# The final gather of a routed layer: a semaphore for each group of eight gathers, and ACT's table set named at the start of the stage

**Trace summary.** One profiled execution on the slowest core, in us unless ns is written; L12 is line 12 of the kernel. 1 busy time (PEld: TensorE's weight loads), 2 busy tenths in 40 slices (PEclk: granted clock), 3 DMA queues, 4 the chain that ended last, 5 costly groups with the idle time before them and its releaser, 6 DMA issues. The chain is left out here.

```text
span 2694.5 us, 40524 instructions
## 1 busy us (share of the span) xinstructions
PE 2118.2 (79%) x14215; PEld 1113.7 (41%) x14232; DVE 1441.3 (53%) x2402; ACT 799.7 (30%) x1243; POOL 655.3 (24%) x418
## 2 busy tenths in 40 slices
PE   4887777699999999958999999447689873889910
PEld 1333222244444444414444444136465543568810
DVE  4888989501111110033699999957555435534434
ACT  4555555322222222242323222001123351212213
POOL 4888888400000000010000000001022300620055
PEclk7999998899999999979999999759888875899965
DMA  5555555300000000002033322236511020159932
GB/s 203 186 177 181 191 189 190 128 0 0 0 0 0 0 0 0 0 27 65 15 99 99 76 70 70 63 111 211 146 17 23 9 95 17 48 164 282 287 84 78
DMA packets 230408, 242.69 MB, mean 90 GB/s; under 512 B 113519, under 2 KB 182320, under 8 KB 230192
## 3 DMA queue, kind: packets, MB, share of 16 engines
q1 hardware_dynamic: 210210, 222.56, 27.4%
q0 software_dynamic: 5632, 12.59, 1.4%
q10 hardware_dynamic: 14478, 6.50, 0.8%
HBM read 177.64 MB, written 51.38 MB: 85 GB/s over the span
## 5 line engine op out<-in xcount | busy, mean ns | idle before, releaser
L408 POOL TENSOR_TENSOR read<-state,crow 128x1024 f32<-128x1024 f32 x128 | 300.6, 2352 | 69.7 <-DVE state L446 69.6
L691 DVE SCALAR_TENSOR_TENSOR X<-p_out,scales,X 128x512 f32 (+1 forms) x16 | 12.0, 750 | 492.6 <-PE p_out L637 492.6
L210 PE MATMUL p_y<-read,centre 128*128 128x512 f32 x512 | 250.7, 607 | 2.3 <-DVE inject L431 1.0
L812 PE MATMUL p_fir<-vs,diag 128*128 128x512 f32 x480 | 217.1, 611 | 44.4 <-DVE acc L1019 44.4
L629 PE MATMUL p_hid<-act,h 128*128 128x512 f32 x512 | 221.6, 594 | 7.5 <-DVE act L685 7.5
L629 PE MATMUL p_hid<-gate,h 128*128 128x512 f32 x512 | 221.0, 593 | 0.0
L321 ACT ACTIVATE decay<-dt,negA 128x512 f32<-128x512 f32 x256 | 175.3, 687 | 143.3 <-DVE state L446 143.0
L827 PE MATMUL p_zc<-X,wconv 128*128 (+1 forms) x384 | 168.4, 598 | 19.7 <-DVE wconv L947 19.4
L921 POOL MEMSET vs<- 128x64 f32 x1 | 0.2, 151 | 685.0 <-POOLq L475 685.0
L446 DVE TENSOR_TENSOR_SCAN state<-decay,state,inject 128x512 f32<-128x512 f32 x128 | 163.3, 1276 | 5.8
L812 PEld LDWEIGHTS p_fir<-vs,diag 128*128 128x128 f32 x480 | 93.2, 196 | 166.3 <-issue 116.8
(11 more groups left out here) (252 smaller groups left out, 3456.5 us busy)
## 6 DMA issues: line engine op xcount, KB each, us to landing
crow<-row_scratch SPq DMA_DIRECT2D x128, 512.0 KB, 3.8
wts<-in_experts SPq DMA_DIRECT2D x96, 384.0 KB, 4.2
scan_in<-record_scratch SPq DMA_DIRECT2D x32, 768.0 KB, 4.3
brow<-row_scratch SPq DMA_DIRECT2D x40, 512.0 KB, 5.0
record_scratch<-rec SPq DMA_DIRECT2D x8, 2560.0 KB, 11.8
slot_scratch<-zeros SPq DMA_DIRECT2D x12, 512.0 KB, 4.9
xin<-slot_scratch SPq DMA_DIRECT2D x96, 64.0 KB, 4.1
result_scratch<-ys ACTq DMA_DIRECT2D x96, 64.0 KB, 3.9
```

What stands on the lines that cost most here:

```text
L210: mm = nc.tensor.matmul(p_y[:, h, :], centre[:, :], read[:, k % READS, half[h]], start=False, stop=(n == NSTATE - 1))
L408: nc.gpsimd.tensor_tensor(read[:, k % READS, :], state[:, k % STATES, :], crow[:, k % CROWS, :], ALU.mult).then_inc(s_read, 1)
L812: mm = nc.tensor.matmul(p_fir[:, h, :], diag[:, j, :], vs[:, e, lo:lo + T], start=(j == 0), stop=(j == PE_TAPS - 1))
```

**Timings so far.**

- time, median of 3 runs: 2701.24 us (2698.84 to 2701.7)
- profiled execution, its own time: 2696.36 us
- profiled execution, span of the profile: 2694.5 us
- first gather of `combine` starts at: 2575.86 us
- last gather starts at: 2675.78 us
- last DVE instruction starts at: 2689.58 us
- POOL busy in L1953, 64 gathers: 71.3 us

**Reference program.**

```python
x = hidden_states.reshape(-1, h)                      # [8192, 128]
shared_out = swiglu(x, shared_gate_w, shared_up_w, shared_down_w)
order = argsort(argmax(x @ gate_w, axis=-1))
d = grouped_mm(silu(g) * u, routed_down_w, tokens_per_expert)   # rows sorted by expert
routed_out = d[argsort(order)]                        # back into token order
x = layernorm(x + shared_out + routed_out)            # eps = 1e-5
```

**Change tried.** Each group of eight gathers gets a semaphore of its own in place of one that counts all 64. POOL no longer waits behind each group; it issues the 64 gathers in one run, and DVE's wait goes to the group's semaphore. ACT's stream begins with a load of the table set `natural_log_exp_and_others`, by name.

```diff
-        s_g, s_eps, s_add, ... = (
-            sem("z_" + n) for n in ("gathered", "eps", "add", ...))
+        s_g = [sem(f"z_gathered{b}") for b in range(B)]
+        s_eps, s_add, ... = (
+            sem("z_" + n) for n in ("eps", "add", ...))
...
             for t in range(NT):
                 pool.indirect_dma_start(out=G[:, t, :], out_offset=None, in_=scratch["results"][:, :],
-                                        in_offset=bass.IndirectOffsetOnAxis(ap=POS[:, t:t + 1], axis=0)).then_inc(s_g, 16)
-                if t % TPB == TPB - 1:
-                    pool.wait_ge(s_g, 16 * (t + 1))
+                                        in_offset=bass.IndirectOffsetOnAxis(ap=POS[:, t:t + 1], axis=0)).then_inc(s_g[t // TPB], 16)
...
         def _(act):
+            nc.scalar.preload_act_table_set(LN_EXP)
             act.wait_ge(s_eps, 1)
...
-                dve.wait_ge(s_g, 16 * TPB * (b + 1))
+                dve.wait_ge(s_g[b], 16 * TPB)
```

More of the change, by code:

```diff
@@ L1942, in combine @@
         cen, sq = sb("cen", [128, 2, TPB, D]), sb("sq_o", [128, 2, TPB, D])
-        s_g, s_eps, s_add, s_sum, s_cen, s_sq, s_var, s_ln, s_rstd, s_done = (
-            sem("z_" + n) for n in ("gathered", "eps", "add", "sum", "cen", "sq", "var", "ln", "rstd", "done"))
+        s_g = [sem(f"z_gathered{b}") for b in range(B)]
+        s_eps, s_add, s_sum, s_cen, s_sq, s_var, s_ln, s_rstd, s_done = (
+            sem("z_" + n) for n in ("eps", "add", "sum", "cen", "sq", "var", "ln", "rstd", "done"))
         s_out = [sem("z_out0"), sem("z_out1")]
```

**Forecast.** The prediction took POOL's issue of the gathers to bound the stage where the change acts. Removed waits, 10.2 us, plus table loads, 2.6 us, made 12.8 us: 2701.2 - 12.8 = 2688.4 us, range 2684 to 2694.

**Effect.** Faster: a run takes 0.63% less time than it did.

The kernel with the change takes 2682.48 us, median of 6 runs (2678.71 to 2684.9). The kernel before, with three more runs beside it, takes 2698.76 us, median of 6 (2695.05 to 2701.7). The ratio is 0.9937, 95% interval 0.9926 to 0.9948: faster by about 17 us, and by more than forecast. The profiled execution took 2683.28 us, with a span of 2681.4 us.

A forecast was written before the change was run, and what follows sets the result against it.

The forecast's parts named there:

- the pace of the stage is POOL's issue: Last stage: POOL's gather issue sets the pace; removing its wait for landings saves 1.46 us in each of seven turns, 10.2 us.
- the two last table loads leave the path: Behind the last landing: two reciprocal roots in series each lose a 1.28 us table load between Ln and Exp, 2.6 us.
- the cost of gathers running beside DVE: Three longer gathers per group, beside DVE's 128x1024 two-input operations, cost about 1.55 us together; taken as unchanged.
- The way to slower that was named: Back-to-back gathers held by DVE's three wide operations, 3.7 us per group for 1.55, about 2703.5 us; slower given 0.02.

**Why the prediction was right in direction and missed its range.**

The main cause of the gain is POOL's wait for a landing at the end of each group of gathers. Before, the next group's first gather started 2.68 to 2.80 us behind the last one's start, after it 1.25 to 1.26 us; over seven turns that is 10.4 us of the 16.5 us by which the stage (from the first gather on, in the profiles) got shorter. A second part is the table load of 1.28 us ahead of each Exp, of which two stood in series at the end, 2.3 us. A third part, 3.9 us, was not forecast: POOL lost less time behind DVE.

**That the pace of the stage is POOL's issue, and the wait 1.46 us of each turn, 10.2 us in all.** Right. The turns lost 10.4 us. With the waits alone removed, and the table loads left in, the stage got 10.5 us shorter (2686.66 us against 2700.24 us, ratio 0.9958, interval 0.9944 to 0.9971).

**That the two last table loads leave the path, 2.6 us, because the LayerNorm stages need one load only.** Right. DVE's wait for the reciprocal root fell from 1.89 to 0.61 us in each group, and the tail, from the last gather's start to the last DVE start, by 2.3 us (two loads of 1.28 us, less 0.25 us by which the last landing came later). With the set named and the waits kept, the stage got 2.66 us shorter (2695.88 us against 2700.24 us, ratio 0.9991, interval 0.9982 to 1.0). The load takes 1.28 us in every row. The Trainium skill, in "ScalarE: Activation LUTs", section "What ACT_TABLE_LOAD costs", gives 1283 ns for the load and about 1380 ns more for a drain at every switch; the first figure agrees with the trace, the second shows nowhere, since DVE's wait shrank by 1.28 us and no more.

**That the cost of gathers running beside DVE stays at 1.55 us in each group.** This is the step that failed: a term that the prediction put at no change, on the ground that DVE does the same work at other moments. It is 0.90 to 0.97 us in groups 4 to 8 of the kernel after, and POOL's busy time in all 64 gathers fell from 71.23 to 67.36 us. Of its three parts only one moved: the gather beside the addition lost 0.86 us before and 0.25 to 0.32 us after, while those beside the centring (0.2 us) and the scaling (about 0.46 us) stayed. The prediction had seen which operations did it and took the cost as a property of the work. It is a property of the phase, the moment of the operation at which the gather starts. A gather that starts between 0.05 and 1.02 us into a two-input operation of DVE (1.22 us long) ends 0.81 to 0.84 us behind that operation, whatever is left of it then, in every such row of this stage, before, after and in the runs with the store, the waits or the table loads altered. Two rows of the kernel before show it:

```profile
2626.03 1.23 DVE L1990 TENSOR_TENSOR G<-G,Y 128x1024 f32<-128x1024 f32 x1 [4.94 <-DMA G<-result_scratch,POS]
2626.27 1.81 POOL L1953 DMA_INDIRECT G<-result_scratch,POS  x1 [1.84 <-DMA G<-result_scratch,POS]
```

DVE ends at 2627.26, the gather at 2628.08. Both were released by one landing, so POOL's wait put the gather 0.24 us into DVE's addition in each of the seven turns, and cost it 0.86 us each time. In the kernel after, around the same turn as the rows of before, the addition starts at 2656.94 and the gather that meets it at 2657.77, 0.83 us into it, and loses 0.28 us. As the held gather ends 0.82 us behind the addition in either kernel, the gathers behind it meet the centring at the same point, which fits that their loss stayed. With DVE's three two-input operations replaced by reductions of the same length that have one input, no gather took over 1.0 us, with the waits (POOL busy 60.91 us) or without (60.88 us). That it is the second input in SBUF, and not the wide output, shows in an earlier stage of the kernel before: 20 indirect scatters that start 0.05 to 0.55 us into a 128x512 operation of 0.69 us, with one input in SBUF and one in PSUM, take 0.96 or 0.97 us, the four that start inside one with both inputs in SBUF 1.77 to 1.96 us.

The Trainium skill, in "SBUF — State Buffer", sections "Who interferes with whom" and "Summary: rules for kernel authors", says that a DVE instruction with two SBUF inputs contends with a GpSimd instruction that reads SBUF, and that the second to issue blocks until the first ends. Where DVE was first these runs agree, and add what it costs an indirect gather: up to 1.05 us (the longest, in the kernel after, took 2.00 us in place of 0.95). Where the gather was first they do not: additions that started 0.41 to 0.48 us into a gather of 0.95 us, in the kernel after, took their plain 1.22 to 1.23 us.

**Why the wait alone is not the whole of it.** The first explanation after the result was that taking the wait out by itself gives the 3.9 us. It doesn't: with the waits removed and the table loads kept, POOL was busy for 70.0 us, since the addition then started within about 0.1 us ahead of a gather in groups 3 to 7 and held it to 1.93 to 2.00 us. What sets that phase is how long the group's last gather takes to land, and that depends on the store of the group before, 512 KB, which is under way at the same time (that both share the transfer engines is the likely reason and is not shown). With the table load in the way the scaling ran 1.28 us later, beside the last gather: that gather was held on POOL for 0.47 us, and the store was issued 0.8 us before POOL was done with it. The addition came 4.12 to 4.21 us behind the last gather's start. In the kernel with both parts of the change it came at 2.86 to 2.99 us. Cutting the store to 64 KB brought the first to about 3.0 us and the second to about 2.55 us, no gather was held by the addition any more, and the named set was then worth 2.57 us of the stage, with nothing on top. So the two parts, worth 10.5 and 2.7 us of the stage each by itself, gave 16.5 us together, and the 3.4 us between are collisions of DVE with POOL and of the store with the gathers.

**The way to slower that was named**, DVE holding POOL for the whole of each operation, was the right mechanism to price and it went the other way. The run with the waits alone removed shows that part of it is real: there the addition did hold a gather for nearly its whole length, and the loss in a group was 1.7 us against the 1.55 us of the kernel before. It never came near the 3.7 us that the prediction named, as a gather started 0.9 us into the centring and 0.63 us into the scaling, with that much less of them left to wait for.

**The base.** The forecast started from 2701.24 us, the median of three runs; that of six is 2698.76 us, 2.5 us lower. Of the 5.9 us between forecast (2688.4 us) and median (2682.48 us), 2.5 us are this, and the rest is about the mis-sized term: 3.9 us more from the gathers, 0.3 us less from the tail. The range ended at 2684 us, 1.5 us above the median; without the 3.9 us, or without the lower base, the time would have lain inside it.

**What to carry to other kernels.**

When a wait is removed, price not only its idle time but the phase that it imposed: engines released by one event start together, and if one holds up the other it does so by the same amount every time. A collision that the profile of before shows with the same length in each round, between engines that one event released, is a sign of such a lock, and it is the one to price again: of the three collisions in a round here only that one changed, from 0.86 to about 0.28 us. Where a small change moves the start of a store or a transfer, look at which landing it meets; two gains that look independent may then sum to more than their parts, as here 16.5 us against 13.1.

**What the runs showed of the hardware that was not expected.**

- An indirect gather issued by POOL, 0.95 us by itself, that starts 0.05 to 1.02 us into a DVE operation of 1.22 us with two SBUF inputs is held and ends 0.81 to 0.84 us behind that operation; a DVE reduction of the same 1.22 us doesn't hold it at all (longest gather 0.997 us), nor does a 128x512 operation with one input in SBUF and one in PSUM hold an indirect scatter (0.96 or 0.97 us in 20 rows of the kernel before).
- Where the gather starts between 0.02 us ahead of the operation's start and 0.02 us behind it, it runs at 0.95 or 0.96 us and DVE's operation takes 1.24 to 1.28 us in place of 1.22 (gather at 2642.64 and addition at 2642.66, 1.24 us, in the run without the named set and with the small store). Where the gather starts further ahead, 0.05 to 0.64 us, both take their plain time, though they overlap. Where it started 0.05 us behind DVE, it lost 1.05 us. So the loss jumps between nothing and a whole operation within 0.03 us.
- A 512 KB store of the stage's result delays the landing of a 64 KB gather by an amount that hangs on when it is issued. From the end of POOL's row for a group's last gather to DVE's addition it is 1.5 to 1.7 us undisturbed. With the store issued 2.05 us ahead of that end (kernel after) it is 1.9 to 2.0 us, and with the store 0.8 us ahead (waits removed, no named set) 2.7 to 2.8 us. A store of 64 KB issued at the same moments leaves it at 1.55 to 1.7 us. With the whole store issued only 0.2 to 0.3 us ahead of that end, in two groups of the kernel after with one-input operations, it is 1.6 us, as if there were no store.
